# A channel mix run as a pipeline over batches, with the shifted products and the clamp on ScalarE

## What was changed

The loop over pairs of batches is written out as straight code. TensorE makes the keys of batch b+1 ahead of the outputs of batch b. VectorE mixes batch b+2 between the four outputs of batch b, one piece ahead of each, and squares the keys of b+1 ahead of them. The shifted products (`earlier`) and the clamp of the keys move from VectorE to ScalarE, which runs the clamp of b+1, the shifted products of b+2, and then the gates of b. `earlier` becomes two whole buffers instead of one row, and `mixed` has three buffers instead of two. An output tile's PSUM bank is waited for one by one instead of the whole batch, and semaphores count pieces instead of batches.

```diff
--- before.py
+++ after.py
@@ -798,86 +798,128 @@
         tensors, weights = early
         wr, wk, wv, mu = (tensors[n] for n in ("w_r", "w_k", "w_v", "mu"))
         rest = sb("one_less_mu", [P, 2, DK])
-        earlier = sb("earlier", [P, S])
-        mixed = [sb(f"mixed{u}", [P, 2, DK, S]) for u in range(2)]
+        earlier = [sb(f"earlier{u}", [P, 2, DK, S]) for u in range(2)]
+        mixed = [sb(f"mixed{u}", [P, 2, DK, S]) for u in range(3)]
         k_act = [sb(f"k_act{u}", [P, DK, S]) for u in range(2)]
         gate, gated = sb("gate", [P, 2, D]), sb("gated", [P, D])
         ps_k, ps_o = psum("ps_k", 2 * DK), psum("ps_rv", QT)
-        mixed_ready, k_ready = C.sem("mixed_ready"), C.sem("k_ready")
-        k_acted, out_ready, gate_ready, out_taken = C.sem("k_acted"), C.sem("out_ready"), C.sem("gate_ready"), C.sem("out_taken")
+        rest_ready, shifted, mixed_ready = C.sem("rest_ready"), C.sem("shifted"), C.sem("mixed_ready")
+        k_ready, k_positive, k_squared = C.sem("k_ready"), C.sem("k_positive"), C.sem("k_squared")
+        out_ready, gate_ready, out_taken = C.sem("out_ready"), C.sem("gate_ready"), C.sem("out_taken")
+        PIECES = [(i, c) for i in range(2) for c in range(DK)]
 
         with nc.Block() as block:
             @block.vector
             def _(dve):
                 dve.wait_ge(weights, 64)
-                nc.vector.tensor_scalar(rest[:], mu[:], -1.0, 1.0, ALU.mult, ALU.add)
-                nc.vector.memset(earlier[:, 0:1], 0.0)
-                dve.drain()
-                with dve.Fori(0, B // 2) as pair:
-                    for u in range(2):
-                        b = pair * 2 + u
-                        dve.wait_ge(out_ready, pair * 2 * QT)
-                        for i in range(2):
-                            for c in range(DK):
-                                nc.vector.tensor_scalar(earlier[:, 1:], C.nT[:, c, bass.ds(b * S, S - 1)],
-                                                        rest[:, i, c:c + 1], None, ALU.mult)
-                                dve.drain()
-                                nc.vector.scalar_tensor_tensor(out=mixed[u][:, i, c, :], in0=C.nT[:, c, batch_cols(b)],
-                                                               scalar=mu[:, i, c:c + 1], in1=earlier[:],
-                                                               op0=ALU.mult, op1=ALU.add)
-                                dve.drain()
-                        dve.sem_inc(mixed_ready, 1)
-                        for c in range(DK):
-                            dve.wait_ge(k_ready, b * DK + c + 1)
-                            bank = ps_k[u * DK + c]
-                            ins = nc.vector.tensor_scalar(k_act[u][:, c, :], bank[:], 0.0, None, ALU.max)
-                            dve.drain()
-                            ins = nc.vector.tensor_tensor(k_act[u][:, c, :], k_act[u][:, c, :], k_act[u][:, c, :], ALU.mult)
-                            ins.then_inc(k_acted, 1)
-                        for t in range(QT):
-                            dve.wait_ge(gate_ready, b * QT + t + 1)
-                            nc.vector.tensor_tensor(gated[:], gate[:, t % 2, :], ps_o[t][:, D:], ALU.mult).then_inc(out_taken, 1)
-                            dve.drain()
-                            x_tile = C.x[:, b * QT + t, :]
-                            nc.vector.tensor_tensor(x_tile, x_tile, gated[:], ALU.add)
-                            dve.drain()
+                nc.vector.tensor_scalar(rest[:], mu[:], -1.0, 1.0, ALU.mult, ALU.add).then_inc(rest_ready, 1)
+                for u in range(2):
+                    nc.vector.memset(earlier[u][:, :, :, 0:1], 0.0)
+                dve.drain()
+
+                def mix(b, n):
+                    i, c = PIECES[n]
+                    dve.wait_ge(shifted, b * len(PIECES) + n + 1)
+                    if b >= 3 and n == 0:
+                        dve.wait_ge(out_ready, (b - 2) * QT)
+                    ins = nc.vector.scalar_tensor_tensor(out=mixed[b % 3][:, i, c, :], in0=C.nT[:, c, b * S:(b + 1) * S],
+                                                         scalar=mu[:, i, c:c + 1], in1=earlier[b % 2][:, i, c, :],
+                                                         op0=ALU.mult, op1=ALU.add)
+                    ins.then_inc(mixed_ready, 1)
+
+                def square(b):
+                    for c in range(DK):
+                        dve.wait_ge(k_positive, b * DK + c + 1)
+                        keys = k_act[b % 2][:, c, :]
+                        nc.vector.tensor_tensor(keys, keys, keys, ALU.mult).then_inc(k_squared, 1)
+
+                def add_output(b, t):
+                    dve.wait_ge(gate_ready, b * QT + t + 1)
+                    nc.vector.tensor_tensor(gated[:], gate[:, t % 2, :], ps_o[t][:, D:], ALU.mult).then_inc(out_taken, 1)
+                    dve.drain()
+                    x_tile = C.x[:, b * QT + t, :]
+                    nc.vector.tensor_tensor(x_tile, x_tile, gated[:], ALU.add)
+                    dve.drain()
+
+                for b in range(2):
+                    for n in range(len(PIECES)):
+                        mix(b, n)
+                square(0)
+                for b in range(B):
+                    if b + 1 < B:
+                        square(b + 1)
+                    for t in range(QT):
+                        if b + 2 < B:
+                            mix(b + 2, t)
+                        add_output(b, t)
 
             @block.tensor
             def _(pe):
                 pe.wait_ge(weights, 64)
-                with pe.Fori(0, B // 2) as pair:
-                    for u in range(2):
-                        b = pair * 2 + u
-                        pe.wait_ge(mixed_ready, b + 1)
-                        pe.wait_ge(k_acted, pair * 2 * DK)
-                        for m in range(DK):
-                            for c in range(DK):
-                                ins = nc.tensor.matmul(ps_k[u * DK + m][:], wk[:, c, m * P:(m + 1) * P],
-                                                       mixed[u][:, 1, c, :], start=(c == 0), stop=(c == DK - 1))
-                            ins.then_inc(k_ready, 1)
-                        for t in range(QT):
-                            pe.wait_ge(out_taken, b * QT)
-                            for c in range(DK):
-                                nc.tensor.matmul(ps_o[t][:, :D], mixed[u][:, 0, c, t * P:(t + 1) * P], wr[:, c, :],
-                                                 start=(c == 0), stop=(c == DK - 1))
-                            pe.wait_ge(k_acted, (b + 1) * DK)
-                            for c in range(DK):
-                                ins = nc.tensor.matmul(ps_o[t][:, D:], k_act[u][:, c, t * P:(t + 1) * P], wv[:, c, :],
-                                                       start=(c == 0), stop=(c == DK - 1))
-                            ins.then_inc(out_ready, 1)
+
+                def keys(b):
+                    pe.wait_ge(mixed_ready, (b + 1) * len(PIECES))
+                    if b >= 2:
+                        pe.wait_ge(k_positive, (b - 1) * DK)
+                    for m in range(DK):
+                        for c in range(DK):
+                            ins = nc.tensor.matmul(ps_k[b % 2 * DK + m][:], wk[:, c, m * P:(m + 1) * P],
+                                                   mixed[b % 3][:, 1, c, :], start=(c == 0), stop=(c == DK - 1))
+                        ins.then_inc(k_ready, 1)
+
+                def output(b, t):
+                    if b:
+                        pe.wait_ge(out_taken, (b - 1) * QT + t + 1)
+                    for c in range(DK):
+                        nc.tensor.matmul(ps_o[t][:, :D], mixed[b % 3][:, 0, c, t * P:(t + 1) * P], wr[:, c, :],
+                                         start=(c == 0), stop=(c == DK - 1))
+                    pe.wait_ge(k_squared, (b + 1) * DK)
+                    for c in range(DK):
+                        ins = nc.tensor.matmul(ps_o[t][:, D:], k_act[b % 2][:, c, t * P:(t + 1) * P], wv[:, c, :],
+                                               start=(c == 0), stop=(c == DK - 1))
+                    ins.then_inc(out_ready, 1)
+
+                keys(0)
+                for b in range(B):
+                    if b + 1 < B:
+                        keys(b + 1)
+                    for t in range(QT):
+                        output(b, t)
 
             @block.scalar
             def _(act):
-                with act.Fori(0, B // 2) as pair:
-                    for u in range(2):
-                        b = pair * 2 + u
-                        for t in range(QT):
-                            act.wait_ge(out_ready, b * QT + t + 1)
-                            if t >= 2:
-                                act.wait_ge(out_taken, b * QT + t - 1)
-                            else:
-                                act.wait_ge(out_taken, b * QT)
```

(33 more changed lines are left out.)

## The program it belongs to

```python
def _reference_tuple_inner(x, W_r, W_k, W_v, mu_r, mu_k):
    B, T, C = x.shape
    x_prev = jnp.concatenate([jnp.zeros((B, 1, C), x.dtype), x[:, :-1, :]], axis=1)
    xr = mu_r * x + (1.0 - mu_r) * x_prev
    xk = mu_k * x + (1.0 - mu_k) * x_prev
    r = jax.nn.sigmoid(jnp.einsum('btc,dc->btd', xr, W_r))
    k = jnp.einsum('btc,dc->btd', xk, W_k)
    k_act = jnp.square(jax.nn.relu(k))
    out = r * jnp.einsum('btc,dc->btd', k_act, W_v)
...
x = x + _L2_ffn_ref(_layernorm(x, axis=-1), L2_ffn_W_r, L2_ffn_W_k, L2_ffn_W_v, L2_ffn_mu_r, L2_ffn_mu_k)
```

## Baseline

| | us |
|---|---|
| median of three runs | 6087.02 |
| the profiled execution's own time | 6064.5 |
| its span | 6062.6 |
| TensorE matmul busy in the span | 4834.9 (80%) |
| VectorE busy | 3652.7 (60%) |
| ScalarE busy | 2149.3 (35%) |
| granted TensorE clock, mean | 0.904 |

### One profiled run, no edit

How to read it: one execution, slowest core, us unless ns; L and a number is a source line. 1 busy time by engine, 2 the same in 40 slices (tenths; PEclk the granted TensorE clock), 3 DMA queues, 4 the chain that set the end, 5 groups by cost and what they waited for, 6 DMA issues and landing times. The chain is left out here.

```text
span 6062.6 us, 85854 instructions
## 1 busy us (share of the span) xinstructions
PE 4834.9 (80%) x26576; PEld 2452.7 (40%) x26588; DVE 3652.7 (60%) x7125; ACT 2149.3 (35%) x3809; POOL 1951.8 (32%) x1730
## 2 busy tenths in 40 slices
PE   6999999856949996579999999975799958888323
PEld 4555555524723333234444444433233324444212
DVE  4888888850047676656666666665567755555602
ACT  3222222212316565233333333331456534444000
POOL 2667666723232110014333443430211101110044
PEclk8999999878969999789999999988799979999666
DMA  3433333314622221000000000000222212221026
GB/s 105 123 92 98 91 92 91 91 45 152 200 75 70 67 63 35 0 28 1 1 0 0 0 0 0 0 6 2 65 67 65 63 48 59 63 63 39 1 102 134
DMA packets 267796, 348.11 MB, mean 57 GB/s; under 512 B 109288, under 2 KB 192362, under 8 KB 262444
## 3 DMA queue, kind: packets, MB, share of 16 engines
q1 hardware_dynamic: 226860, 250.92, 15.2%
q0 software_dynamic: 40704, 94.24, 5.8%
HBM read 252.99 MB, written 90.70 MB: 57 GB/s over the span
## 5 line engine op out<-in xcount | busy, mean ns | idle before, releaser
L2692 DVE TENSOR_REDUCE neg_max<-ps_scores 128x1 f32<-128x512 f32 (+3 forms) x1536 | 916.6, 622 | 561.8 <-PE ps_scores L2336 304.2
L2562 ACT ACTIVATE exps<-ps_scores_T 128x512 f32<-128x512 f32 (+3 forms) x1536 | 797.8, 543 | 854.0 <-PE ps_scores_T L2351 493.8
L1554 POOL DMA_INDIRECT gathered<-kv_table,row_index x768 | 798.5, 1040 | 419.1 <-issue 232.1
L2336 PE MATMUL ps_scores<-k_stack,q_stack 96*128 96x512 bf16 (+4 forms) x1536 | 566.9, 370 | 116.5 <-DVE neg_max L2692 89.1
L1749 PE MATMUL ps_picked<-ctx_T,kv_parts 128*64 128x512 bf16 x5376 | 617.1, 384 | 10.3 <-DVE ctx_T L1947 4.8
L731 DVE TENSOR_TENSOR exps<-ps_scores_T,max_spread 128x1024 f32<-128x1024 f32 x256 | 313.3, 1224 | 504.8 <-PE ps_scores_T L511 439.3
L2351 PE MATMUL ps_scores_T<-q_stack,k_stack 98*128 98x512 bf16 (+4 forms) x1536 | 551.7, 361 | 52.4 <-DMA q_stack<-max_parts 24.7
L1947 DVE TENSOR_SCALAR ctx_T<-index_all,key_numbers 128x1024 bf16<-128x1024 f16 x896 | 382.7, 491 | 119.4 <-PE ps_picked L1749 72.6
L651 ACT ACTIVATE exps<-exps 128x1024 f32<-128x1024 f32 x256 | 270.6, 1057 | 448.4 <-DVE exps L731 448.4
L1749 PEld LDWEIGHTS ps_picked<-ctx_T,kv_parts 128*64 128x64 bf16 x5376 | 293.9, 111 | 311.0 <-issue 51.2
L438 POOL TENSOR_TENSOR total<-total,exps 128x1024 f32<-128x1024 f32 x128 | 300.9, 2351 | 297.8 <-ACT exps L651 297.7
(11 more groups left out here) (451 smaller groups left out, 8043.8 us busy)
## 6 DMA issues: line engine op xcount, KB each, us to landing
index_all<-index_rows SPq DMA_DIRECT2D x224, 256.0 KB
q_parts_dram<-q_parts SPq DMA_DIRECT2D x144, 128.0 KB
k_parts_dram<-k_parts SPq DMA_DIRECT2D x144, 128.0 KB
q_stack<-q_parts_dram SPq DMA_DIRECT2D x96, 192.0 KB
k_stack<-k_parts_dram SPq DMA_DIRECT2D x96, 192.0 KB
kv_table<-kv_rows SPq DMA_DIRECT2D x128, 128.0 KB
gathered<-kv_table,row_index POOLq DMA_INDIRECT x768
q_stack<-q_parts_dram SPq DMA_DIRECT2D x96, 128.0 KB
```

Of the source, the lines that this page charges most:

```text
L1554: nc.gpsimd.indirect_dma_start(got[x][:, t, n - pen[hp], h, :], None, table[u][hp // 2], bass.IndirectOffsetOnAxis(ap=row_idx[u][:, t, hp, ...
L2336: ins = nc.tensor.matmul(ps_s[u % 2][:, :keys(t)], stack["q"][c][:MAX_ROW, hh, t * P:(t + 1) * P], stack["k"][c][:MAX_ROW, hh, :keys(t)], ...
L2562: nc.scalar.activation(exps[i % 2][:, h, q0:], ps_t[u % 2][:, q0:], ACT.Exp).then_inc(exp_done, 1)
L2692: nc.vector.tensor_reduce(neg_max[ahead[1] % 2][:, u:u + 1], ps_s[u % 2][:, :keys(t)], AX_X, ALU.max, negate=True).then_inc(maxed, 1)
```

## Timing with the edit

Change in run time: -0.86%.

| | us |
|---|---|
| before, median of four runs | 6089.22 (6086.43 to 6094.23) |
| after, median of four runs | 6031.33 (6026.25 to 6045.47) |
| ratio after to before | 0.9914 (95% interval 0.9897 to 0.9931) |
| the profiled execution after, and its span | 6026.25, 6024.5 |
| the channel mix in the span: before, after | 169.4, 103.6 |

The kernel is faster by 57.9 us. On a second chip, with seven runs of before, the same two kernels took 6082.55 and 6016.09 us, a ratio of 0.9892 (0.9872 to 0.9912), or 66.5 us.

What follows compares the result with a forecast made beforehand. The prediction took a closed ring of waits between VectorE and TensorE to bound the stage: six periods of 14.8 us (89) plus 29 for fill and last outputs give about 118 us, 51 saved, so 6087 becomes 6036 us, range 6022 to 6050.

Steps and rivals of the forecast that it cites:

- the broken ring: Channel-mix stage, 169.4 us: VectorE and TensorE wait for each other in turn; breaking this saves 51 us.
- the period of a batch: Steady batch of the changed stage: 13.9 to 16.2 us, taken as 14.8; six make 89 us.
- end of the keys to the first gated output: Start of a period: ScalarE's clamp 0.6 us, four shifted products 3.0, first gate 0.38, given as 4.2 us.
- three output steps with their mixes, the last mix to its end: VectorE's part of a period: three output steps of 1.24 us, each followed by a 0.75 us mix; 6.1 with gaps.
- hand-overs: Passing work between engines within a period, included in its 13.9 to 16.2 us without a size of its own.
- The output steps: VectorE in each period: 1.24 us for each of three output steps, each followed by a mix of 0.75.
- The shifted products: ScalarE, before any gate of a batch: four at an estimated 0.75 us each, 3.0 us.
- The keys: TensorE's key matmuls, started by the last mix: 3.4 us at the high clock, 5.7 us as before.
- The fill and the drain: Stage's ends: first shifts and mix 4 us, two rounds of keys 9.4, last two batches' outputs 15.2; 29 added.
- The rival: Written-out stage: instruction stalls and ScalarE table reloads; 8.5 us more a batch ends near 6104 us; slower: 0.02.

## Review

### Why the prediction was right, and where its sum was off

The forecast was 6036 us with a range of 6022 to 6050; it measured 6031.33, and 6016.09 on a second chip, just below the range. The direction and the mechanism held; the gain in the stage was sized too small, 51 us against 65.8. That the forecast came within 5 us all the same is partly luck: the whole kernel gained 57.9 us in that comparison, 8 less than its stage, and 66.5 us on the second chip.

**The main cause is the broken ring.** Before, TensorE waited while VectorE mixed a batch, and VectorE waited while TensorE made keys and gates; a batch took about 21 us. With the new order alone, shifted products and clamp still on VectorE, the stage took 111.6 us instead of 169.4, which is 57.8 of the 65.8 us. (This kernel is written out as well; an estimate from VectorE's gaps in the loop before puts that at under 4 us.) With the move to ScalarE alone it took 151.5 us, only 17.9 less: the engine that was relieved had nothing else to do in the closed ring, and waited 48.6 us for the clamped keys. The two add up to more than the whole, since both remove some of the same waits.

**Part of that gain is the clock.** TensorE was idle for 7.3 to 8.2 us ahead of every batch's keys. The first records of the keys then came 0.85 us apart, at the 1.2 GHz level (granted clock 0.50 in a stretch of such records), and in all but one batch they changed to 0.43 us, the 2.4 GHz level, before the keys ended. The kernel before with filler matmuls in that idle time took 154.6 us for the stage, 14.8 less, with the same work on the other engines. The Trainium skill ("TensorE: Matmul & The Clock Gate", Part 1) says that there are only these two levels and that idle time leads to the lower one. The trace agrees in its two spacings. After the change the idle time is 1.63 us and every steady key matmul is fast.

**The step that was mis-sized is the period of a batch.** I took 14.8 us; it is 12.24.

| term of the period | predicted us | measured us |
|---|---|---|
| end of the keys to the first gated output | 4.2 | 3.38 |
| three output steps with their mixes, the last mix to its end | 6.1 | 5.10 |
| keys | 3.4 to 5.7, in effect 4.3 | 3.70 |
| hand-overs | 0.2 | 0.06 |
| sum | 14.8 | 12.24 |

- *The output steps.* I took 1.24 us for an output step from the loop before and 0.75 for a mix. With the stage written out, an output step and a mix start 1.67 us after the one before. The gap inside an output step is 0.09 us instead of 0.18, the one behind it 0.07 instead of 0.20, and the next output step starts 0.08 us ahead of the end of the mix, behind which the changed program has no drain. The kernel with the order alone, also written out, has the same gaps, and those that kept the loop have the long ones. That is 1.0 us a batch.
- *The shifted products.* I estimated 0.75 us each for ScalarE; they take 0.71 us, but start 0.61 us apart, as each starts ahead of the end of the one before. Clamp, four shifted products and first gate were 0.6, 3.0 and 0.38 us, which is 3.98 and not the 4.2 that I wrote; they took 0.50, 2.44 and 0.40. That is 0.8 us a batch with the slip.
- *The keys.* I took a value between the fast clock and the slow one. By my own sum TensorE would have been idle for some 3.6 us ahead of them (an estimate: 14.8 us less 4.3 for the keys and 6.9 for the outputs). That lies between 3.06 us, after which the keys of a batch were fast, and 4.6 us, after which they were slow in the loop with the move alone. The shorter period left 1.63 us, and the clock stayed up: 0.6 us a batch.

About 2.6 us over six periods is 15 us, which is the miss; the first of the six gave 1.4 us of it back. The fill and the drain were sized right: 12.8 and 16.0 us, together 28.8, where I had 29. That first steady batch took 13.67 us instead of 12.24, mainly because ScalarE loads its table for the sigmoid there once (1.28 us).

**That the shifted products hold back the gates was right.** When they were spread between the gates, and nothing else was changed, a batch took 11.15 us instead of 12.24 and the stage 96.4 us.

**The rival did not come.** I priced a kernel slower by code stalls and by a table load at each change between clamp, copy and sigmoid. By my sum 6.4 us more a batch would already have used up the gain. The stage has one table load. The Trainium skill ("ScalarE: Activation LUTs", section "Table sets: the hidden batching unit") says that cheap functions such as relu and copy are in every set. The trace agrees: after the sigmoid's load all later clamps and shifted products ran without another. With the loop kept and the same work moved to ScalarE it was not so: two loads came in each pass, eight in all, four of them ahead of shifted products. The written-out stage shows no stall for instructions inside it: its last five periods agree to 0.01 us. Whether written-out code delays what is ahead of it was not settled: of eight profiles, the stage began 7 to 20 us later in the four with written-out code than in the four with the loop, while the timed runs of one chip show the full 66.5 us for a stage gain of 65.8. Behind the stage there was no such delay.

### What to carry to other kernels

Where two engines wait for each other in turn, first reorder so that each has the next batch's work in hand, and only then move work between engines: the order alone (with its written-out code) brought 88% of this gain, the move alone 27%. When a forecast shortens TensorE's idle time, price the matmuls behind it from a row with an idle time of that length: the same keys took 3.70 us after 1.63 us and 5.1 to 6.8 us after 7.3 us and more. In a stage of 170 us inside a kernel of 6000, read a variant from its stage in the trace: two variants whose stages differ by 8 us had ratios of 0.9889 and 0.9892 in the timed runs.

### What was not expected of the hardware

- TensorE's clock after an idle time of 2.6 us was not always the same. With the order alone, the keys of four steady batches ran at 0.43 us a record and those of two at 0.85 to begin with, after idle times of about 2.6 us in all six; that made batches of 13.2 and 14.6 us. After 1.63 us no steady batch of the changed kernel was slow, nor was the one after 3.06 us, in either of its two profiles; after 4.6 us and more every batch had slow records. The length of the idle time alone does not tell which it will be.
- VectorE's gap between the product and the addition of an output step was 0.18 us in the kernels with the loop and 0.09 us in those with written-out code. Over 32 output steps that is some 3 us of VectorE's time. That the loop computes the address of the `x` tile is one possible reason and not shown: shifts and mixes in the same loop, whose addresses it computes too, mostly follow with 0.07 to 0.08 us.
- The same code ahead of the stage took from 4070 to 4090 us, and the whole difference arose in the first 2700 us, where the stages that move data by DMA lie. So a difference of one profile against another says little about such stages.
